# Three layer normalisations applied by ACT with a scale and a bias per row, in a decoder layer on one core

**Profiler page.** How to read it: one execution, slowest core, us unless ns; L and a number is a source line. 1 busy time by engine, 2 the same in 40 slices (tenths; PEclk the granted TensorE clock), 3 DMA queues, 4 the chain that set the end, 5 groups by cost and what they waited for, 6 DMA issues and landing times.

```text
span 1636.1 us, 27926 instructions
## 1 busy us (share of the span) xinstructions
PE 1518.8 (93%) x11350; PEld 1103.7 (67%) x11366; DVE 1434.1 (88%) x1775; ACT 856.9 (52%) x924; POOL 206.2 (13%) x154
## 2 busy tenths in 40 slices
PE   7589899999999999999999999999999999898864
PEld 6364767778686867777686867768686867556453
DVE  5789998989989898988989898998989898799975
ACT  1316355665636365664736465664736466653633
POOL 1341302020200102020200202020100202000000
PEclk9789999999999999999999999999999999999887
DMA  6343404032140405022040405023040504104000
GB/s 225 125 52 117 62 15 75 2 60 30 31 59 15 75 14 75 2 52 37 24 65 15 75 3 84 5 48 41 24 65 15 75 2 75 14 1 72 2 13 13
DMA packets 100132, 75.88 MB, mean 46 GB/s; under 512 B 6044, under 2 KB 85148, under 8 KB 99496
## 3 DMA queue, kind: packets, MB, share of 16 engines
q1 hardware_dynamic: 100008, 74.10, 24.7%
HBM read 52.58 MB, written 20.97 MB: 45 GB/s over the span
## 4 chain that ended last, share of the span: by engine, by line
PE 82%; DVE 9%; ACT 4%; issue 3%; POOL 1%; DMA 0%; SPq 0%; POOLq 0%; DVEq 0%; ACTq 0%
PE psum L824 19%; PE psum L955 13%; PE psum L886 8%; PE psum L974 7%; PE psum L992 7%; PE psum L844 6%; PE psum L865 6%; PE psum L899 6%; DVE mneg L1305 2%; ACT attn_mem L1026 2%; PE psum L928 2%; PE psum L910 2%; PE psum L984 1%; PE psum L822 1%; ACT ffn_mem L1023 1%
## 5 line engine op out<-in xcount | busy, mean ns | idle before, releaser
L1305 DVE TENSOR_REDUCE mneg<-psum 128x4 f32<-128x1024 f32 x256 | 301.6, 1216 | 15.4 <-PE psum L865 13.3
L1026 ACT ACTIVATE attn_mem<-psum 128x1024 f32<-128x1024 f32 x256 | 253.2, 1028 | 78.1 <-PE psum L899 73.2
L1023 ACT ACTIVATE ffn_mem<-psum 128x1024 f32<-128x1024 f32 (+1 forms) x112 | 104.2, 935 | 263.1 <-PE psum L920 136.2
L899 PE MATMUL psum<-attn_mem,kst 98*128 98x512 bf16 x512 | 144.8, 387 | 11.3 <-ACT ffn_mem L1023 4.4
L865 PE MATMUL psum<-kst,attn_mem 96*128 96x256 bf16 x1024 | 141.8, 275 | 11.5 <-DVE mneg L1305 7.2
L1412 DVE TENSOR_TENSOR ffn_mem<-ffn_mem 128x1024 f32<-128x1024 f32 x128 | 150.2, 1212 | 0.5
L886 PE MATMUL psum<-attn_mem,vpad 128*32 128x256 f32 x2048 | 138.8, 388 | 9.0 <-ACT attn_mem L1026 7.9
L974 PE MATMUL psum<-had,ffn_mem 128*128 128x128 f32 x1024 | 125.3, 279 | 18.8 <-DVE ffn_mem L1412 18.1
L974 PEld LDWEIGHTS psum<-had,ffn_mem 128*128 128x128 f32 x1024 | 121.6, 194 | 29.7 <-issue 24.3
L865 PEld LDWEIGHTS psum<-kst,attn_mem 96*128 96x128 bf16 x1024 | 94.3, 98 | 51.9 <-DVE mneg L1305 10.9
L992 PE MATMUL psum<-downT,qdT 128*128 128x512 fp8e4 x512 | 118.5, 386 | 7.3 <-ACT qdT L1023 7.3
(11 more groups left out here) (149 smaller groups left out, 2611.4 us busy)
## 6 DMA issues: line engine op xcount, KB each, us to landing
attn_mem<-q_dram SPq DMA_DIRECT2D x192, 128.0 KB, 6.9
q_dram<-work SPq DMA_DIRECT2D x48, 256.0 KB, 2.5
...
ffn_mem<-in_L_ffn_w_gate SPq DMA_DIRECT2D x1, 4096.0 KB, 21.4
...
```

Of the source, the lines that this page charges most:

```text
L899: last = mm(region(v, n)[:, h * L:(h + 2) * L], kst[0:KM, g, t * P:(t + 1) * P], qst[0:KM, GQ * g + h:GQ * g + h + 2, :], start=True, stop ...
L1023: return nc.scalar.activation(dst, src, ACT.Copy)
L1026: return nc.scalar.activation(dst, src, ACT.Exp, **kw)
L1305: nc.vector.tensor_reduce(mneg[:, h, t, GQ * g:GQ * (g + 1)], region(f"max{u}", n).rearrange("p (h t) -> p h t", h=GQ), AX_X, ALU.max, neg ...
```

**Old kernel.**

- median of 3 runs: 1643.77 us
- the profiled execution: 1637.97 us, span 1636.1 us
- PE (TensorE) busy: 1518.8 us, 93%
- DVE busy: 1434.1 us, 88%
- ACT busy: 856.9 us, 52%
- POOL busy: 206.2 us, 13%
- chain that ended last: PE 82%, DVE 9%, ACT 4%, issue 3%, POOL 1%
- PE idle before L865, until DVE's L1305: 7.2 us
- PE idle before L886, until ACT's L1026: 7.9 us
- PE idle before L974, until DVE's L1412: 18.1 us in 2 waits

**Reference program.**

```python
def _layernorm(x, axis=-1, eps=1e-05):
    m = jnp.mean(x, axis=axis, keepdims=True)
    v = jnp.var(x, axis=axis, keepdims=True)
    return (x - m) / jnp.sqrt(v + eps)

# attention: phi = elu + 1, 16 heads of 32
kv_sum = jnp.cumsum(phi_k * v, axis=1)
context = (phi_q * kv_sum).reshape(B, L, D) * SCALE
# cross attention to ctx_512 (256 x 128 per batch): 32 query heads, 8 key heads of 16
weights = jax.nn.softmax(scores, axis=-1)
# feed forward 512 -> 2048 -> 512: Hadamard transform and 8-bit rounding of the activations, ternary weights
def h_bitlinear(x, w):
    return jnp.einsum('bsh,oh->bso', act_quant(fwht(x)), weight_quant(w))
...
x = _layernorm(x + _L0_attn_ref(x, ...), axis=-1)
x = _layernorm(x + _L0_xattn_ref(x, ctx_512, ctx_512), axis=-1)
x = _layernorm(x + _L0_ffn_ref(x, ...), axis=-1)
```

**Patch.** The three applications move from DVE's list to ACT's, where they are `Identity` activations: root times x plus a bias, with a scale and a bias per row. The bias is minus the mean times the root; POOL makes it right behind the root, in one operation of 128x1 for each tile. So each normalisation has two more operations on POOL. In the lists all other steps keep their order.

```diff
-        ln1 = signal("ln1", 8)
-        rstd1 = signal("rstd1", 1)
+        ln1 = signal("ln1", 6)
+        y1_made = signal("y1_made", LT)
+        rstd1 = signal("rstd1", 3)
...
-        rstd2 = signal("rstd2", 1)
+        rstd2 = signal("rstd2", 3)
...
-        rstd3 = signal("rstd3", 2)
+        rstd3 = signal("rstd3", 4)
...
# ACT
+                def x_norm(self, n):
+                    after(act, rstd1, n)
+                    for t in range(LT):
+                        nc.scalar.activation(y1[:, n % 2, t, :], y1[:, n % 2, t, :], ACT.Identity, bias=shift[:, t:t + 1],
+                                             scale=rstd[:, t:t + 1]).then_inc(y1_made.sem, 1)
+
+                def d_norm(self, n):
+                    after(act, rstd2, n)
+                    for t in range(LT):
+                        after(act, stored[t], n - 2)
+                        nc.scalar.activation(y2[:, n % 2, t, :], r2[:, t, :], ACT.Identity, bias=fshift[:, t:t + 1],
+                                             scale=frstd[:, t:t + 1]).then_inc(y2_made.sem, 1)
+
+                def c_norm(self, n, t):
+                    after(act, rstd3, n, 2 * (t + 1))
+                    r3 = y2[:, n % 2]
+                    nc.scalar.activation(r3[:, t, :], r3[:, t, :], ACT.Identity, bias=gshift[:, t:t + 1],
+                                         scale=grstd[:, t:t + 1]).then_inc(y3_made.sem, 1)
...
# DVE
-                def x_norm(self, n):
-                    after(dve, rstd1, n)
-                    for t in range(LT):
-                        nc.vector.tensor_scalar(y1[:, n % 2, t, :], y1[:, n % 2, t, :], mv[:, t, 0:1], rstd[:, t:t + 1],
-                                                ALU.subtract, ALU.mult).then_inc(ln1.sem, 1)
...
# POOL
-            def inverse_root(dst, src, sig):
-                nc.gpsimd.tensor_tensor(dst, src, neg_half[:, 0:dst.shape[1]], ALU.pow).then_inc(sig.sem, 1)
+            def root_and_shift(n, root, off, var, m_v, sig, first, tiles):
+
+                a, b = tiles[0], tiles[-1] + 1
+                nc.gpsimd.tensor_tensor(root[:, a:b], var[:, a:b], neg_half[:, a:b], ALU.pow).then_inc(sig.sem, 1)
+                after(pool, sig, n, first + 1)
+                for t in tiles:
+                    nc.gpsimd.tensor_scalar(off[:, t:t + 1], m_v[:, t, 0:1], root[:, t:t + 1], -1.0,
+                                            ALU.mult, ALU.mult).then_inc(sig.sem, 1)
```

More of the change, by code:

```diff
@@ new lines, in decoder_layer @@
+                t_quarter.1.3@0 s_scores.0@0 x_q.3@1 s_scores.1@0 s_scores.2@0 s_pv.0@0 s_scores.3@0 s_scores.4@0 s_pv.1@0
+                s_scores.5@0 s_scores.6@0 s_scores.7@0 s_pv.2@0 s_mT.1@0 x_kst.0@1 s_pv.3@0 s_scores.8@0 s_scores.9@0
+                s_scores.10@0 x_norm@1 s_scores.11@0 s_pv.4@0 s_scores.12@0 s_pv.5@0 s_scores.13@0 s_scores.14@0 s_scores.15@0
+                s_pv.6@0 x_kst.1@1 x_split@1 s_pv.7@0 x_load@2 x_q1@1 t_quarter.2.0@0 x_k.1@2 t_quarter.2.1@0 t_quarter.2.2@0
+                d_norm@0 t_quarter.2.3@0 d_hT@0 d_hx@0 d_round@0 d_row@0 x_q.3@2 s_mT.0@1 d_qx@0 s_scores.0@1 c_gate.0@0
@@ new lines, in decoder_layer @@
+                c_gate.1@0 c_gate.2@0 c_gate.3@0 s_scores.1@1 s_scores.2@1 s_scores.3@1 s_pv.0@1 s_scores.4@1 s_pv.1@1
+                s_scores.5@1 s_scores.6@1 s_pv.2@1 s_mT.1@1 s_scores.7@1 x_kst.0@2 s_pv.3@1 s_scores.8@1 s_scores.9@1 c_H.0.0@0
+                s_pv.4@1 s_scores.10@1 c_H.0.1@0 s_scores.11@1 s_scores.12@1 s_scores.13@1 s_scores.14@1 s_scores.15@1 s_pv.5@1
+                s_pv.6@1 x_kst.1@2 c_round.0@0 s_pv.7@1 x_norm@2 c_H.1.0@0 c_H.1.1@0 c_q.0@0 x_load@3 x_split@2 c_round.1@0
@@ new lines, in decoder_layer @@
+                s_scores.15@2 s_pv.5@2 s_pv.6@2 c_round.0@1 x_kst.1@3 s_pv.7@2 x_norm@3 c_H.1.0@1 c_H.1.1@1 c_q.0@1 x_load@4
+                x_split@3 c_round.1@1 x_q1@3 d_norm@2 x_k.1@4 c_q.1@1 c_norm.0@1 c_norm.1@1 d_hT@2 d_hx@2 d_round@2 s_mT.0@3
+                d_row@2 d_qx@2 x_q.3@4 c_gate.0@2 s_scores.0@3 c_gate.1@2 c_gate.2@2 c_gate.3@2 s_scores.1@3 s_scores.2@3
+                s_scores.3@3 s_pv.0@3 s_scores.4@3 s_pv.1@3 s_scores.5@3 s_scores.6@3 s_pv.2@3 s_mT.1@3 s_scores.7@3 x_kst.0@4
@@ new lines, in decoder_layer @@
+                s_pv.3@3 s_scores.8@3 s_scores.9@3 c_H.0.0@2 s_pv.4@3 s_scores.10@3 c_H.0.1@2 s_scores.11@3 s_scores.12@3
+                s_scores.13@3 s_scores.14@3 s_scores.15@3 s_pv.5@3 s_pv.6@3 c_round.0@2 x_kst.1@4 s_pv.7@3 x_norm@4 c_H.1.0@2
+                c_H.1.1@2 c_q.0@2 x_load@5 x_split@4 c_round.1@2 x_q1@4 d_norm@3 x_k.1@5 c_q.1@2 c_norm.0@2 c_norm.1@2 d_hT@3
+                d_hx@3 d_round@3 d_row@3 s_mT.0@4 d_qx@3 x_q.3@5 c_gate.0@3 s_scores.0@4 c_gate.1@3 c_gate.2@3 c_gate.3@3
@@ new lines, in decoder_layer @@
+                c_round.0@4 x_kst.1@6 s_pv.7@5 x_norm@6 c_H.1.0@4 c_H.1.1@4 c_q.0@4 x_load@7 x_split@6 c_round.1@4 x_q1@6
+                d_norm@5 c_norm.0@4 x_k.1@7 c_q.1@4 c_norm.1@4 d_hT@5 d_hx@5 d_round@5 d_row@5 s_mT.0@6 d_qx@5 x_q.3@7
+                c_gate.0@5 s_scores.0@6 c_gate.1@5 c_gate.2@5 c_gate.3@5 s_scores.1@6 s_scores.2@6 s_scores.3@6 s_pv.0@6
+                s_scores.4@6 s_pv.1@6 s_scores.5@6 s_scores.6@6 s_pv.2@6 s_mT.1@6 s_scores.7@6 x_kst.0@7 s_pv.3@6 s_scores.8@6
+                s_scores.9@6 c_H.0.0@5 s_pv.4@6 s_scores.10@6 c_H.0.1@5 s_scores.11@6 s_scores.12@6 s_scores.13@6 s_scores.14@6
@@ new lines, in decoder_layer @@
+                s_pv.3@7 s_scores.8@7 s_scores.9@7 c_H.0.0@6 s_pv.4@7 s_scores.10@7 c_H.0.1@6 s_scores.11@7 s_scores.12@7
+                s_scores.13@7 s_scores.14@7 s_scores.15@7 s_pv.5@7 s_pv.6@7 c_round.0@6 x_kst.1@8 s_pv.7@7 x_norm@8 c_H.1.0@6
+                c_H.1.1@6 c_q.0@6 x_load@9 x_split@8 c_round.1@6 x_q1@8 d_norm@7 c_norm.0@6 x_k.1@9 c_q.1@6 c_norm.1@6 d_hT@7
+                d_hx@7 d_round@7 d_row@7 s_mT.0@8 d_qx@7 x_q.3@9 c_gate.0@7 s_scores.0@8 c_gate.1@7 c_gate.2@7 c_gate.3@7
@@ new lines, in decoder_layer @@
+                x_q1@10 d_norm@9 c_norm.0@8 x_k.1@11 c_q.1@8 c_norm.1@8 d_hT@9 d_hx@9 d_round@9 d_row@9 s_mT.0@10 d_qx@9
+                x_q.3@11 c_gate.0@9 s_scores.0@10 c_gate.1@9 c_gate.2@9 c_gate.3@9 s_scores.1@10 s_scores.2@10 s_scores.3@10
+                s_pv.0@10 s_scores.4@10 s_pv.1@10 s_scores.5@10 s_scores.6@10 s_pv.2@10 s_mT.1@10 s_scores.7@10 x_kst.0@11
+                s_pv.3@10 s_scores.8@10 s_scores.9@10 c_H.0.0@9 s_pv.4@10 s_scores.10@10 c_H.0.1@9 s_scores.11@10 s_scores.12@10
@@ new lines, in decoder_layer @@
+                s_scores.15@11 s_pv.5@11 s_pv.6@11 x_kst.1@12 c_round.0@10 s_pv.7@11 x_norm@12 c_H.1.0@10 c_H.1.1@10 c_q.0@10
+                x_load@13 x_split@12 c_round.1@10 x_q1@12 d_norm@11 c_norm.0@10 x_k.1@13 c_q.1@10 c_norm.1@10 d_hT@11 d_hx@11
+                d_round@11 d_row@11 s_mT.0@12 d_qx@11 x_q.3@13 c_gate.0@11 s_scores.0@12 c_gate.1@11 c_gate.2@11 c_gate.3@11
+                s_scores.1@12 s_scores.2@12 s_scores.3@12 s_pv.0@12 s_scores.4@12 s_pv.1@12 s_scores.5@12 s_scores.6@12
@@ new lines, in decoder_layer @@
+                s_pv.2@12 s_mT.1@12 s_scores.7@12 x_kst.0@13 s_pv.3@12 s_scores.8@12 s_scores.9@12 c_H.0.0@11 s_pv.4@12
+                s_scores.10@12 c_H.0.1@11 s_scores.11@12 s_scores.12@12 s_scores.13@12 s_scores.14@12 s_scores.15@12 s_pv.5@12
+                s_pv.6@12 c_round.0@11 x_kst.1@13 s_pv.7@12 x_norm@13 c_H.1.0@11 c_H.1.1@11 c_q.0@11 x_load@14 x_split@13
+                c_round.1@11 x_q1@13 d_norm@12 c_q.1@11 c_norm.0@11 x_k.1@14 c_norm.1@11 d_hT@12 d_hx@12 d_round@12 s_mT.0@13
+                d_row@12 d_qx@12 x_q.3@14 c_gate.0@12 s_scores.0@13 c_gate.1@12 c_gate.2@12 c_gate.3@12 s_scores.1@13
@@ new lines, in decoder_layer @@
+                s_scores.2@13 s_scores.3@13 s_pv.0@13 s_scores.4@13 s_pv.1@13 s_scores.5@13 s_scores.6@13 s_pv.2@13 s_mT.1@13
+                s_scores.7@13 x_kst.0@14 s_pv.3@13 s_scores.8@13 s_scores.9@13 c_H.0.0@12 s_pv.4@13 s_scores.10@13 c_H.0.1@12
+                s_scores.11@13 s_scores.12@13 s_scores.13@13 s_scores.14@13 s_scores.15@13 s_pv.5@13 s_pv.6@13 c_round.0@12
+                x_kst.1@14 s_pv.7@13 x_norm@14 c_H.1.0@12 c_H.1.1@12 c_q.0@12 x_load@15 x_split@14 c_round.1@12 x_q1@14
@@ new lines, in decoder_layer @@
+                c_norm.0@12 c_q.1@12 d_norm@13 x_k.1@15 d_hT@13 c_norm.1@12 d_hx@13 d_round@13 d_qx@13 d_row@13 s_mT.0@14
+                c_gate.0@13 c_gate.1@13 s_scores.0@14 c_gate.2@13 s_scores.1@14 s_scores.2@14 s_scores.3@14 s_pv.0@14
+                s_scores.4@14 c_gate.3@13 s_pv.1@14 s_scores.5@14 s_scores.6@14 s_pv.2@14 s_scores.7@14 x_kst.0@15 s_pv.3@14
+                s_mT.1@14 x_q.3@15 s_scores.8@14 s_scores.9@14 s_scores.10@14 s_pv.4@14 s_scores.11@14 s_scores.12@14 c_H.0.0@13
+                s_pv.5@14 s_scores.13@14 s_scores.14@14 s_scores.15@14 s_pv.6@14 x_kst.1@15 c_H.0.1@13 s_pv.7@14 c_round.0@13
@@ new lines, in decoder_layer @@
+                c_H.1.0@13 c_H.1.1@13 c_q.0@13 c_round.1@13 d_norm@14 d_hT@14 d_hx@14 c_norm.0@13 x_norm@15 c_q.1@13 x_split@15
```

(93 more changed lines are left out.)

231 lines of the change are left out of this document (50 added, 181 removed).

**Effect.** Change in run time: +1.0%.

The kernel after the change takes 1660.05 us (median of 6 runs, 1656.64 to 1661.45), the kernel before 1641.82 us beside it; the ratio is 1.0104, 95% interval 1.0091 to 1.0117. It is slower by 18 us.

What follows compares the result with a forecast made beforehand. TensorE was taken to bound the middle, with single hand-off chains counting at the two ends. Terms of -3 us in the middle, +6 and +1 us at the ends and -2.5 us for DVE's queue summed to +1.5 us: 1645 us, range 1638 to 1653.

Steps and rivals of the forecast that it cites:

- TensorE sets the pace in the middle: From 500 to 1000 us TensorE is busy 494.1 of 500 us, so DVE's relief can only fill its few waits.
- The prediction's way to the faster side: DVE at 90% delays TensorE more than the idle rows show; without that the time falls to about 1637 us.
- its 3.4 us a batch: Delay per batch from busy DVE that the change might remove, for a time of about 1637 us.
- An application on ACT costs 0.806 us: Each of 96 applications, taken from ACT's rounding of the same 128x512 tile; about 77 us, 4.8 us a batch.
- a bias on POOL 0.74: Each of 96 tiny new POOL operations takes perhaps 0.74 us, as POOL's inverse root of one column.
- some 55 us leave DVE: Over the whole kernel, 96 applications of about 0.54 us each come off DVE.
- the middle 3 us of gain: DVE's relief fills TensorE's few waits: -3 us allowed, with ACT's own hand-overs to TensorE a little later in exchange.
- The way to the slower side: In ACT's in-order list, waiting for POOL's bias delays exponentials and PSUM copies: 0.5 us in 16 batches, 1653 us; slower by over 0.2%: 0.33.
- The hand-offs at the ends: First normalisation of the first batch and batch 15, second of batch 15: about +2 us each, about +6 us.
- 1 us at the last store: The very last third normalisation adds one bias operation and 0.27 us: +1 us.
- 2.5 us for DVE's shorter queue: In the first 180 us and the last 150, DVE's shorter queue gives about -2.5 us.

**Why the prediction was wrong.**

Forecast: 1645 us, 1638 to 1653, most likely no change (1643.77 us had been measured before the change, and 1641.82 with three more runs). Measured: 1660.05 us. The main cause: ACT runs its list in order, and the applications were put before work that TensorE or DVE waits for soon, while TensorE set the pace and gained nothing from DVE's relief. With all applications back on DVE and POOL's new operations kept, the kernel took 1642.08 us against 1641.84 before (ratio 1.0009, 0.9994 to 1.0025), so the 18 us come with the applications on ACT; by the interval at most 4 us of them could be POOL's. They fall on several places: in the profile TensorE's lag, the time by which it starts the same step later than in the kernel before, was 5.0 us at 273 us, 12.2 at 1379, 14.8 at 1470, 19.4 at 1481 and 21.0 at 1627 us.

- *TensorE sets the pace in the middle, so little is to be gained there.* Right. DVE's busy time fell from 452.9 to 437.6 us in the 500 us from 500 us on, and TensorE got no faster. The prediction's way to the faster side, 1637 us, did not come (and its 3.4 us a batch would be 54 us in 16 batches, not 8). The Trainium skill says in "Perfetto Trace Analysis", section "Optimizing Scalar/DVE Operations", that moving work to Scalar may make sense "if DVE is saturated". DVE, busy 91% of that stretch before, was not what bound this kernel, and the runs decide against the move.
- *An application on ACT costs 0.806 us, a bias on POOL 0.74, and some 55 us leave DVE for 77 on ACT.* The first was right (0.805 to 0.834 us). The bias was put too high: 0.275 to 0.574 us in the mean, by kind. DVE lost 49 us and ACT gained 68.
- *ACT, busy 288.7 of 500 us, has room for this.* True as a mean, and the step that failed. The sum gave the middle 3 us of gain; this term was mis-sized, and on the wrong side. The middle cost about 7 us: the lag grew by 0.6 us a batch, from 5.0 to 12.2 us. The prediction took ACT's load as a share of 500 us and did not look at the one stretch in which the list puts the first normalisation. There ACT ran without a gap but 0.38 us, and the copy that the down projection waits for had 0.47 us to spare; 1.54 us were put before it. With both tiles of that normalisation back on DVE in batches 2 to 14, and also with only one of two, the growth was gone.
- *The way to the slower side: a normalisation on ACT that waits for POOL's bias holds back what stands behind it, 0.5 us in each of 16 batches, 1653 us, chance of a slower kernel 0.33.* The in-order list was the right place to look. The wait was another: in the middle ACT did not wait for the bias (0.4 us in all 32 applications of the first normalisation); the applications' own 1.54 us held the copy back. That its 0.5 us a batch lies near the measured 0.6 is luck.
- *The hand-offs at the ends cost 2 us each, three of them, and 1 us at the last store, less 2.5 us for DVE's shorter queue.* The mechanism was right and the size short, as it counted only the operations' lengths and not the queue. For the very first normalisation 2 us came out, in part by luck: from the start of POOL's root to TensorE's first transpose of y the time grew from 1.9 to 3.9 us, with biases of 0.5 us in place of 1.5, but 0.9 us in which ACT was still at two copies of FFN weights when the biases were ready (73.4 us). The root itself came 2.1 us earlier in that profile, so that TensorE lost nothing there. The biases of the second normalisation of batch 14 were ready at 1481.35 us, 4.3 us before ACT came to them, behind a copy and two roundings; with the third normalisation of batch 13 and the first of batch 15 put before the next copy for the down projection, this cost 4.6 us between 1470 and 1481 us. The last store cost 0.7 us.
- *What the parts gave.* By medians, putting all the applications from 1460 us on back on DVE gave 3.3 us by itself (1656.80 us). This and the first normalisation of batches 2 to 14 together gave 7.4 us (1652.66 us). Batches 0 and 1 on top gave 6.3 us (1646.40 us), so the two ends were worth some 10 us where the prediction had put 4.5. Which of the first two batches' hand-offs costs how much no run separates, nor what DVE's shorter queue gave. The last 4.3 us, between 1646.40 and 1642.08 us, would be the second and third normalisations of the batches between; but the two ratios' intervals overlap (1.0013 to 1.0036, 0.9994 to 1.0025), and the lag grew by 0.4 us only over the middle, so this part is weak.
- *TensorE's clock* stood in no term of the prediction. It is why the parts do not add. With the first normalisation of batches 2 to 14 on DVE the lag no longer grew in the middle, which is worth 7.1 us against the profile with all on ACT, and the whole still took 1660.39 us. In that profile TensorE ran at half clock for 6.8 us more up to 273 us, 10.3 us more between 1379 and 1470 us and 10.0 us more behind 1481 us, and there it fell back by 1.9, 3.7 and 3.3 us more, 8.9 us in all. Eight matmuls that took 1.89 us took 3.62 us. Between 1379 and 1470 us this holds over all the profiles: 3.4 us of half clock go with 1.2 us of new lag, 6.8 with 2.6 and 3.4, 10.2 with 4.2 and 17.1, three times, with 6.1 to 6.3. Over the executions the median granted clock is 0.966 (4 runs) against 0.970 (6 runs): 0.004 x 1660 us x 2 is 13 us more at half clock, by this estimate up to 6.6 us of matmul time if TensorE is busy in it. The Trainium skill says in "TensorE: Matmul & The Clock Gate", section "What's actually happening", that the slow clock is the default and activity releases it, and that one and the same kernel shows different numbers of slow matmuls from run to run. The traces agree as far as half clock lies where TensorE waited more (none from 280 to 1360 us, where it was busy 99% of the time before the change; it was busy 75% from 1360 to 1650 us), and executions of one kernel spread over 5 to 9 us, the slower ones mostly at a lower mean clock.
- *What makes the clock fall more often in one kernel than in another* stays open. A middle without new waits is not enough: the kernel before, that with no application on ACT and that with batches 0 and 1 on DVE as well have one, and had 0, 10.2 and 6.8 us of half clock between 1379 and 1470 us, against 17.1 in the other three without these waits.
